# Choosing four of sixteen experts by sorted maxima and marking in place of comparing all pairs

### What does this kernel compute?

```python
def _route(scores, bias_corr):          # scores: (rows, 16)
    s_choice = scores + bias_corr
    gs = s_choice.reshape(T, G, E // G)                       # G = 4 groups of 4
    group_scores = jnp.sum(jax.lax.top_k(gs, 2)[0], axis=-1)
    gidx = jax.lax.top_k(group_scores, TOPK_G)[1]             # 2 of 4 groups
    gmask = jnp.sum(jax.nn.one_hot(gidx, G, dtype=scores.dtype), axis=1)
    smask = jnp.repeat(gmask, E // G, axis=1)
    masked = jnp.where(smask > 0, s_choice, 0.0)
    topk_idx = jax.lax.top_k(masked, TOPK)[1]                 # 4 of 16 experts
    topk_w = jnp.take_along_axis(scores, topk_idx, axis=1)
    topk_w = topk_w / (jnp.sum(topk_w, axis=-1, keepdims=True) + 1e-20)
    return (topk_idx, topk_w * SCALE)
```

### Which lines change?

After the group mask, the ranks of 16 values by comparison of all pairs (`rank(..., E0, ranks)`) are no longer computed. For each of the four tiles of rows, `max` gives the eight largest of the row's 16 values in descending order; the last four of these are overwritten with -3e38; `match_replace` writes 3e38 in place of the values that are found. The row is padded to 24 elements with eight of -3e38, set once in each batch by a `memset` after the copy to `hT`. An expert is selected where the result equals 3e38. The ranks of the four groups are computed as before. The planned time of the code behind it goes from 19 to 15 units.

```diff
-            hid, relu, big = room([P, 9, T]), room([P, 2, T]), room([P, 2, 1024])
+            hid, relu, big = room([P, 9, T]), room([P, 2, T]), room([P, 2, 64])
+            padded, marked, top = room([P, NT, 24]), room([P, NT, 24]), room([P, NT, 8])
...
-            elog, choice, masked, ranks, sel, wsel = (sc[:, i] for i in range(6))
+            elog, choice, sel, wsel = (sc[:, i] for i in (0, 1, 4, 5))
+            masked, none, found = padded[:, :, 0:E0], -3e38, 3e38
...
                 dve.tensor_copy(hT[:, :], bank[:, 0, :]).then_inc(S("hT_ready"), 1)
 
+                dve.memset(padded[:, :, E0:24], none)
                 yield 8.0
...
-                rank(st, dve, big, masked, E0, ranks)
-                yield 19.0
-                link(dve, dve.tensor_scalar(sel, ranks, 3.5, None, ALU.is_lt))
+                for j in range(NT):
+                    i = dve.max(top[:, j, :], masked[:, j, :])
+                link(dve, i)
+                link(dve, dve.memset(top[:, :, 4:8], none))
+                for j in range(NT):
+                    i = dve.match_replace(marked[:, j, :], top[:, j, :], padded[:, j, :], found)
+                link(dve, i)
+                yield 15.0
+                link(dve, dve.tensor_scalar(sel, marked[:, :, 0:E0], found, None, ALU.is_equal))
                 link(dve, dve.tensor_tensor(wsel, sel, sig, ALU.mult))
```

### What does the profiler show before the change?

How to read it: one execution, slowest core, us unless ns; L and a number is a source line. 1 busy time by engine, 2 the same in 40 slices (tenths; PEclk the granted TensorE clock), 3 DMA queues, 4 the chain that set the end, 5 groups by cost and what they waited for, 6 DMA issues and landing times. The chain is left out here.

```text
span 2955.0 us, 48935 instructions
## 1 busy us (share of the span) xinstructions
PE 2235.5 (76%) x17390; PEld 1137.2 (38%) x17406; DVE 2013.7 (68%) x3639; ACT 1537.1 (52%) x3073; POOL 1232.6 (42%) x1267
## 2 busy tenths in 40 slices
PE   4899996887899996664846777877722985889886
PEld 1233333444344443553732333333322982233332
DVE  5789876786565663554246889889863226888884
ACT  3678882111465654332436777666420223767775
POOL 3342403443443420332354666766754443442310
PEclk9999997777899998776877988898955997999998
DMA  3311100000111111001950000000003981222210
GB/s 102 99 27 42 30 16 0 1 1 1 23 39 40 43 36 54 25 21 28 300 176 0 1 0 1 0 0 1 1 29 98 299 273 39 44 40 50 44 30 15
DMA packets 127481, 152.80 MB, mean 52 GB/s; under 512 B 19976, under 2 KB 108616, under 8 KB 126632
## 3 DMA queue, kind: packets, MB, share of 16 engines
q1 hardware_dynamic: 120648, 136.12, 17.1%
q0 software_dynamic: 6592, 13.56, 1.3%
HBM read 96.15 MB, written 25.59 MB: 41 GB/s over the span
## 5 line engine op out<-in xcount | busy, mean ns | idle before, releaser
L478 DVE TENSOR_REDUCE a_mx<-banks 128x2 f32<-128x1024 f32 (+3 forms) x768 | 806.0, 1087 | 240.5 <-PE banks L1039 127.0
L887 ACT ACTIVATE a_prob<-banks 128x512 f32<-128x512 f32 (+3 forms) x1536 | 744.6, 541 | 277.3 <-PE banks L1077 155.0
L1104 PE MATMUL banks<-a_prob,a_vaug 128*32 128x256 f32 (+2 forms) x5632 | 434.2, 390 | 0.2
L2210 POOL TENSOR_TENSOR m_hc<-m_h,m_cs 128x512 f32<-128x512 f32 x256 | 332.2, 1320 | 132.1 <-DVE m_h L2075 126.2
L1077 PE MATMUL banks<-a_Qs,a_Ks 64*128 64x512 bf16 (+3 forms) x1536 | 326.4, 366 | 52.9 <-DMA a_Qs<-a_negm 30.1
L2075 DVE TENSOR_TENSOR_SCAN m_h<-banks,m_u 128x512 f32<-128x512 f32 x256 | 301.1, 1210 | 21.1 <-issue 21.1
L1030 PE MATMUL banks<-a_Ks,a_Qs 63*128 63x512 bf16 (+3 forms) x1536 | 285.0, 368 | 37.7 <-DVE a_mx L478 30.3
L2358 PE MATMUL banks<-m_hc,kc 128*128 128x512 f32 x512 | 292.5, 656 | 9.6 <-DVE m_yf L2192 8.5
L2266 ACT ACTIVATE banks<-m_dt,acoef 128x512 f32<-128x512 f32 x256 | 174.9, 688 | 137.5 <-DVE m_h L2075 136.6
L1030 PEld LDWEIGHTS banks<-a_Ks,a_Qs 63*128 63x128 bf16 x1536 | 74.2, 93 | 331.9 <-issue 163.7
L1104 PEld LDWEIGHTS banks<-a_prob,a_vaug 128*32 128x32 f32 x5632 | 119.1, 109 | 156.6 <-issue 115.4
(11 more groups left out here) (429 smaller groups left out, 4240.5 us busy)
## 6 DMA issues: line engine op xcount, KB each, us to landing
c_wbuf<-in_w2e SPq DMA_DIRECT2D x71, 512.0 KB
b_wbuf<-in_w1e SPq DMA_DIRECT2D x39, 578.0 KB
a_Ks<-a_parts SPq DMA_DIRECT2D x252, 64.0 KB
a_Qs<-a_parts SPq DMA_DIRECT2D x252, 64.0 KB
rows_in<-in_unused SPq DMA_DIRECT2D x1, 4579.5 KB, 17.7
c_yb<-rows_in SPq DMA_DIRECT2D x71, 64.5 KB
a_mixed_in<-rows_back SPq DMA_DIRECT2D x16, 256.0 KB, 4.3
a_Qs<-a_negm SPq DMA_DIRECT2D x192, 2.0 KB
```

Source lines behind the costliest of these rows:

```text
L478: dve.tensor_reduce(both[:, :, c], m_bank(u)[:, :, 0:keys[c % NT]], AX.X, ALU.max).then_inc(S("m_read"), 1)
L887: act.activation(prob[:, n % DEEP, first_query[kt]:T], s_bank(u)[:, first_query[kt]:T], ACT.Exp, scale=scale).then_inc(S("s_read"), 1)
L1104: i = pe.matmul(V[32 * hl:32 * hl + 32, q0:q1], vaug[:, b % 3, kt, g % NG * GH + hl, :], prob[:, (4 * a + hl) % DEEP, q0:q1], start=kt == ...
L2210: gp.tensor_tensor(hc[:, n % 6, :], h[:, n % 4, :], cs[:, k % 4, :], ALU.mult).then_inc(S("weighed"), 1)
```

### How fast was the old version?

| | |
|---|---|
| median of 3 runs | 2944.87 us (2943.6 to 2948.09) |
| the profiled execution's own time | 2956.76 us |
| its span | 2955.0 us |
| granted TensorE clock, mean | 0.861 of full speed |
| VectorE busy in the span | 2013.7 us (68%) |
| TensorE (matmul) busy in the span | 2235.5 us (76%) |
| the mixture in the trace | about 450 us to 730 us from the span's start |
| VectorE busy in 460 to 710 us | 201.89 us of 250 |
| TensorE busy in 460 to 710 us | 202.42 us of 250 |

### Did it help?

The edit hardly moved the run time (-0.48%).

| | before | with the change |
|---|---|---|
| time, median | 2944.69 us (2942.97 to 2948.09, 6 runs) | 2931.4 us (2922.41 to 2937.61, 6 runs) |
| ratio to before | | 0.9952, 95% interval 0.9934 to 0.9971 |
| span of the profiled execution | 2955.0 us | 2935.8 us |
| VectorE busy in the span | 2013.7 us | 1963.1 us |

What follows compares the result with a forecast made beforehand. VectorE was taken to set the end in the first batch, with TensorE's work covering most routing later. First batch 6.5, four others 7.0, memset -1.0: 12.5 us off 2944.87, so 2932.4 us, between 2925 and 2940.

Steps and rivals of the forecast that it cites:

- most of what VectorE saves is hidden: All eight batches: VectorE is free 6.5 us sooner per batch, 52 us over eight, mostly without shortening the kernel.
- every batch gives an equal share: Rival in the follow-up experiments: VectorE and GpSimd are relieved alike in every batch, 1.9 us each; no chance given.
- the nine small operations cost 1.9 us a batch: New selection on VectorE: four maxima, memset, four replacements at 0.17 us make 1.5 us, with three links 1.9 us.
- The way to a slower kernel: Each of eight maxima and replacements takes about 1.3 us: 10.4 us, time about 2953 us; chance of slower 0.02.
- the three waits of 2.3 us give nothing: Three later batches: VectorE's addition starts as TensorE's down matmuls end, so TensorE's 2.3 us of waits there yield no gain.
- the first batch gives the whole 6.5 us: First batch: the spread matmul follows VectorE's own order, so the full 6.5 us saved on VectorE is gained.
- nothing overlaps: First batch: TensorE stands idle until VectorE has the routing weights, so VectorE sets the end.
- the odd batches give at most 7.0 us: The other four batches where TensorE waited for routed weights: at most 12.0 - 5.0 = 7.0 us.
- the padding's memset costs 0.12 us in each batch: Memset of the padding, ahead of work feeding TensorE: about 0.12 us in each batch, 1.0 us in all.
- the sum: Whole kernel: 6.5 + 7.0 - 1.0 = 12.5 us off 2944.87 us, giving 2932.4 us.

Runs made afterwards that it cites:

- second trace: Kernel before with planned-time mark 15 instead of 19: 2949.53 us, timed once; change with mark left at 19: 2933.02 us against 2945.81 us, ratio 0.9955.

### Why was the prediction right in its total, and which of its terms were not?

The forecast was 2932.4 us, 12.5 us below the kernel before; the kernel took 2931.4 us. The main cause of the measured gain: TensorE waited for the routing weights that VectorE computed, in the first batch and in the odd ones, and the new selection takes VectorE 1.32 us where the ranks by all pairs took 8.45 us. TensorE's waits for the weights fell from 12.0 to 3.3 us, all its waits in the mixture by 9.0 us, and the mixture from 268.3 to 253.3 us.

- That most of what VectorE saves is hidden. Right. VectorE was busy 48.9 us less in the mixture, and the kernel became 13 to 14 us faster. With the new selection in batches 2, 4 and 6 alone (counted from 0) VectorE was busy 20.4 us less and the time stayed (ratio 1.0003, interval 0.9988 to 1.0019). What was saved became idle time of 7.67 us ahead of the addition to the residual, which waits for TensorE's down products. This refutes that every batch gives an equal share.

- That the nine small operations cost 1.9 us a batch. They cost 1.32 us: four MAX8 0.41 us together, a replacement 0.17 us with a load of its values of 0.09 us ahead of it. The way to a slower kernel, at 1.3 us for each, is far off. Its time of 2953 us does not follow from its own terms either: 2 us more in each of eight batches and 1 us of memset make about 2962 us, and in the five batches in which TensorE waited about 2956 us.

- That the three waits of 2.3 us give nothing, as VectorE's addition to the residual starts when the down products end. Right for these batches by themselves, but with no margin: in the kernel before VectorE's last operation ahead of that addition ended at 545.55 us, level with the down products (545.51 us). With the new selection in the odd batches alone TensorE came earlier, and two of these waits grew from 0.78 to 1.91 us; with the change in all batches they are 0.78 us again. So the new selection in these batches keeps some 2.3 us that would be lost again if only the odd ones had it.

- That the first batch gives the whole 6.5 us, since nothing overlaps in it and VectorE sets the end. The mechanism held, the size missed; and "nothing overlaps" was too strong, as TensorE worked on hidden units there until 4.96 us before the weights came. The spread matmul started 5.04 us earlier (26.74 to 21.70 us into the mixture; 26.93 to 21.66 us in a second trace of each), and VectorE's routing became shorter by just as much, 18.23 to 13.18 us. The selection gave 7.1 us, but other small operations that stood beside GpSimd's squares grew from 0.2 to as much as 1.0 us, and took 2.1 us back. With the nine squares of that batch moved to ScalarE the routing took 7.77 us, the same operations 0.2 us each, and the mixture 247.2 us. So the step that failed, with 5.0 us in place of 6.5 us, is the assumption that shortening one part of a chain on VectorE leaves the rest of it as it was. The Trainium skill, page "SBUF — State Buffer", section "Who interferes with whom", says that VectorE and GpSimd share one pair of SBUF ports, that whoever comes first holds it for its whole instruction, and that a VectorE operation with two SBUF inputs, or in a two-port mode, contends for it, but one with at most one input outside those modes does not. The traces agree: the operations on two tiles and those with a constant were lengthened, from 0.2 us to as much as 1.1 us, while the reduction of one tile (0.22 us) and the four MAX8 (0.41 us) took the same with the squares beside them and without. GpSimd's eight squares ran without a gap from 468.79 to 476.91 us, past the MAX8 at 470.94 us:

```profile
468.79 8.12 POOL L1328 TENSOR_TENSOR a_room<-a_room 128x512 f32<-128x512 f32 x8 [0.67 <-ACT a_room L1340]
```

- That the odd batches give at most 7.0 us. They gave somewhat more: with the new selection in these alone the mixture was 7.9 us shorter and the time 9.7 us by the ratio (interval of the ratio 0.9953 to 0.9981). With the change TensorE does not wait for the weights in these batches at all.

- That the padding's memset costs 0.12 us in each batch, 1.0 us in all. It takes 0.09 us, and the next operation starts 0.65 us behind the copy ahead of it where it was 0.61 us, so 0.04 us a batch or 0.3 us in all, where the forecast had no row for its 0.12 us.

- What the sum had no term for. TensorE's busy time in the mixture fell too, from 217.1 to 211.1 us for the same 912 matmuls, at a granted clock of 0.76 before and 0.78 after. Counted in waits the gain is 9.0 us and not 12.5; the total came out close because 6.1 us of shorter matmuls, which the forecast did not name, stood beside it, and that is luck. A second trace of each kernel gave 217.3 us and 208.4 us. Across six traces with the new selection in some batches or all it was 208.0 to 214.0 us. But with the new selection in the first batch alone, where it was 208.0 us, the mixture was only 3.0 us shorter, as TensorE then waited 3.82 us for the old ranking in each odd batch. So shorter matmuls are worth their time only if VectorE can keep up. Whether they come of the change or of chance between executions stays open.

### What carries over to other kernels?

Count a saving on one engine batch by batch, by who comes last there: here the first batch of the pipelined stage gave 5.0 of 7.1 us, the later ones only the gap that the other engine waited. Before counting the shortened chain at its full saving, look at what other operations of it will now stand beside on the other engine that shares its ports. And look at what the engine that waited does with its own speed: a wait of 0.62 us for the weights of the fourth batch in one trace was 3.82 us in another where the matmuls were faster, and an engine that comes level with another, as VectorE did ahead of its addition, becomes the last one as soon as the other gains.

### What did the runs show of the hardware?

The forecast had no term for the interference between VectorE and GpSimd, and it goes both ways. The first of the old ranking's operations on 1024 elements, begun while no square ran, took 1.22 us, the three behind it 1.95 to 2.06 us beside squares, as this one of the first batch:

```profile
471.55 1.95 DVE L1186 TENSOR_TENSOR a_room<-a_room,kc 128x1024 f32<-128x1024 f32 x1
```

They slowed GpSimd in turn. Its squares in the kernel before and with the change, from the view by lines (count, busy us, mean ns of one):

```profile
L1319 POOL TENSOR_TENSOR a_room<-a_room 128x512 f32<-128x512 f32 x72 | 100.3, 1405 | 108.5 <-ACT a_room L1331 107.7
```

```profile
L1328 POOL TENSOR_TENSOR a_room<-a_room 128x512 f32<-128x512 f32 x72 | 74.6, 1044 | 123.4 <-ACT a_room L1340 123.2
```

With the wide comparisons gone a square takes 1.04 us on the mean in place of 1.41 us, and GpSimd as a whole 25.7 us less in the mixture, without an edit to its own code. An operation of 0.2 us beside a square can take five times its time.
